# A recommendation tower on one core: ten fields by matmul instead of seven, ids spread by DMA, tower on two tiles at once, everything unrolled

### Which function is being tuned?

```
# 2048 samples, 26 id fields, embedding width 128, all float32
e = stack([tbl_f[ids[:, f]] for f in range(26)], axis=1)       # 2048 x 26 x 128
sd = einsum('bfd,bd->bf', e, dense)                            # dense: 2048 x 128
ss = einsum('bfd,bgd->bfg', e, e); pairs = ss[:, iu, ju]       # 325 pairs, upper triangle
h = concatenate([dense, sd, pairs, dense], axis=1)             # 607 columns
h = relu(h @ W_top1 + b_top1)                                  # 607 x 512
h = relu(h @ W_top2 + b_top2)                                  # 512 x 256
y = h @ W_top3                                                 # 256 x 1
```

### What was edited?

The program is written anew with the same arithmetic. Ten fields are looked up in every block, and sixteen are gathered. The ids of the ten fields arrive in SBUF already spread over the partitions by a DMA that reads the same row for each partition; TensorE spreads none, and the compare reads int32 ids from SBUF, one field (256 columns) at a time, with a ring of three one-hot buffers. Look-ups have their own two PSUM banks. Both layers of the tower work on 256 columns in blocks 0 to 6 and on single tiles in the last. All copies of products out of PSUM are ScalarE's. All ids to gather are loaded at the start. The raw tables pass through buffers that are later `h1T` and `w2`. Every block is unrolled. The host lays out ids, tables (padded to 128 partitions) and the rows of `W_top1` in the order of the new items.

```diff
-    MATMUL_TABLES = (12, 13, 14, 15, 17, 18, 20)
-    L0 = 4
-    PAIRED = 2
-    OH = 3
+LOOKED = (0, 3, 7, 9, 12, 13, 14, 15, 17, 18)
+    QUADS = GF // QUAD
+    UNITS = T * QUADS + 1
+    RING = 3
+    RAW = 2
...
+    def units_after(s, j):
+        if s == 0:
+            return {1: [0], 2: [1], 4: [2], 5: [3], 7: [4], 9: [5, 6]}.get(j, [])
+        if s == S - 1:
+            return {0: [0], 2: [1], 4: [2], 9: [3]}.get(j, [])
+        return {0: [0], 1: [1], 2: [2], 3: [3], 4: [4], 5: [5, 6], 6: [7], 9: [8]}.get(j, [])
...
-        idb = [pb(f"idb{j}", [P, PAIRED, BS]) for j in range(2)]
+        lk = [pb(f"lk{j}", [P, BANK]) for j in range(2)]
         mx = [pb(f"mx{j}", [P, BANK]) for j in range(2)]
...
+            def spread_ids(s, h):
+                f0, f1 = (0, HALF) if h == 0 else (HALF, L)
+                sp.dma_start(ids_b[:, f0:f1, :],
+                             ids_spread[s:s + 1, f0:f1, :].to_broadcast([P, f1 - f0, BS])).then_inc(ids_b_in[h], 16)
...
+            for s in range(1, S):
+                sp.wait_ge(onehot_ok, L * (s - 1) + HALF)
+                spread_ids(s, 0)
+                sp.wait_ge(onehot_ok, L * s)
+                spread_ids(s, 1)
+                sp.wait_ge(turned, UNITS * (s - 1) + DENSE + 1)
+                dense_rows(s)
...
+            for s in range(S):
                 for t in range(T):
+                    for q in range(QUADS):
+                        if s > 0:
+                            pool.wait_ge(turned, UNITS * (s - 1) + place(t, q) + 1)
+                        for f in range(QUAD * q, QUAD * q + QUAD):
+                            n = T * s + t
+                            pool.indirect_dma_start(
+                                rows[:, t, f, :], None, tables[f],
+                                bass.IndirectOffsetOnAxis(ids_g[:, n, f:f + 1], 0)
+                            ).then_inc(rows_in[t][q], 16)
...
             def look_up(s, j):
+                g = L * s + j
+                if g >= 2:
+                    pe.wait_ge(looked_copied, g - 1)
+                pe.wait_ge(onehot_ok, g + 1)
+                looked = lk[g % 2][:, 0:BS]
                 for c in range(VC):
+                    pe.matmul(looked, table_hi[:, j, c, :], onehot[g % RING][:, c, :], start=(c == 0), stop=False)
+                    last_mm = pe.matmul(looked, table_lo[:, j, c, :], onehot[g % RING][:, c, :],
                                         start=False, stop=(c == VC - 1))
                 last_mm.then_inc(looked_up, 1)
...
+            for s in range(S - 1):
+                last = s + 1 == S - 1
+                for j in range(L):
+                    look_up(s + 1, j)
+                    for k in units_after(s + 1, j):
+                        turn(s + 1, k)
+                    if j == 1:
+                        turn_feats(s, 0)
+                    elif j == 2:
+                        turn_feats(s, 1)
+                    elif j == 3:
+                        layer1(s, 0)
+                        layer1(s, 1)
+                    elif j == 4:
+                        layer1(s, 2)
+                        layer1(s, 3)
+                    elif j == 5:
+                        layer2(s, 0)
+                        layer2(s, 1)
...
+                else:
+                    layer3(s)
+                    gram(s + 1, 0)
+                    gram(s + 1, 1)
...
+            def compare_ids(s, j):
+                g = L * s + j
+                dve.wait_ge(ids_b_in[0 if j < HALF else 1], 16 * s + 16)
+                if g >= RING:
+                    dve.wait_ge(looked_up, g - RING + 1)
+                for c in range(VC):
+                    last_op = dve.tensor_scalar(onehot[g % RING][:, c, :], ids_b[:, j, :], row_of[:, c:c + 1], None,
+                                                ALU.is_equal)
+                last_op.then_inc(onehot_ok, 1)
...
+            for j in range(RING):
+                compare_ids(0, j)
+            for j in range(L):
+                table_low(j)
+                if RING <= j + 2 < L:
+                    compare_ids(0, j + 2)
+            dve.wait_ge(w1s_in, 32)
+            dve.tensor_tensor(w1s[:, :], w1s[:, :], w1d, ALU.add).then_inc(w1s_ok, 1)
+            for j in range(RING):
+                compare_ids(1, j)
+            for s in range(S):
+                for t in range(T):
+                    gram_turn(s, t)
+                    feats_of_gram(s, t)
+                if s + 1 < S:
+                    for j in range(RING, L):
+                        compare_ids(s + 1, j)
+                    if s + 2 < S:
+                        for j in range(RING):
+                            compare_ids(s + 2, j)
```

More of the change, by code:

```diff
@@ L1, with slots_of, dlrm_tower_kernel @@
 import concourse.bass as bass
+import numpy as np
 from concourse import mybir
 from contextlib import ExitStack
-def dlrm_tower_kernel(nc, dense, ids, tables, W_top1, b_top1, W_top2, b_top2, W_top3, y):
+P = 128
+T = 2
+QUAD = 4
+LOOKED = (0, 3, 7, 9, 12, 13, 14, 15, 17, 18)
+def slots_of(n_tables):
+    return list(LOOKED) + [f for f in range(n_tables) if f not in LOOKED]
+def dlrm_tower_kernel(nc, dense, ids_gather, ids_spread, small, tables, w1_dense, w1_again, w1_pairs,
+                      b_top1, W_top2, b_top2, W_top3, y):
     fp32 = mybir.dt.float32
     fp32r = mybir.dt.float32r
-    fp16 = mybir.dt.float16
     int32 = mybir.dt.int32
@@ L24, in dlrm_tower_kernel @@
     ACT = mybir.ActivationFunctionType
-    P = 128
     B, D = dense.shape
-    F = len(tables)
-    ITEMS = F + 1
-    N1, N2 = W_top1.shape[1], W_top2.shape[1]
     N = B // P
-    T = 2
     S = N // T
     BS = T * P
-    BANK = 512
+    L = len(LOOKED)
+    GF = len(tables)
+    F = L + GF
+    ITEMS = F + 1
+    VC = small.shape[2]
+    N1, N2 = w1_dense.shape[1], W_top2.shape[1]
+    M1, M2 = N1 // P, N2 // P
+    ZK, ZC = w1_pairs.shape[0], w1_pairs.shape[1]
+    Z = ZK * ZC
+    assert Z == F + F * (F - 1) // 2 and small.shape[0] == P
+    pair_at = [F + f * (F - 1) - f * (f - 1) // 2 for f in range(F)]
     GS = 4
@@ L60, in dlrm_tower_kernel @@
[L60 to L106, removed]
@@ L133, in sem @@
             return ctx.enter_context(nc.semaphore(name))
[L135 to L138, removed]
+        ids_g = sb("ids_g", [P, N, GF], int32)
+        ids_b = sb("ids_b", [P, L, BS], int32)
+        rows = sb("rows", [P, T, GF, D])
         dense_sb = sb("dense_sb", [P, T, D])
@@ L213, in blocks, with dense_rows @@
[L213 to L218, removed]
+        tower_done = sem("tower_done")
+        tower_copied = sem("tower_copied")
+        block = ctx.enter_context(nc.Block())
         @block.sync
         def _(sp):
-            ids_t = ids.rearrange("(p n) f -> p n f", n=N)
             dense_t = dense.rearrange("(p n) d -> p n d", n=N)
[L224 to L227, removed]
+            def spread_ids(s, h):
+                f0, f1 = (0, HALF) if h == 0 else (HALF, L)
+                sp.dma_start(ids_b[:, f0:f1, :],
+                             ids_spread[s:s + 1, f0:f1, :].to_broadcast([P, f1 - f0, BS])).then_inc(ids_b_in[h], 16)
+            def dense_rows(s):
+                sp.dma_start(dense_sb[:, :, :], dense_t[:, T * s:T * s + T, :]).then_inc(dense_in, 16)
+            sp.dma_start(ids_g[:, 0:T, :], ids_gather[:, 0:T, :]).then_inc(ids_first_in, 16)
+            spread_ids(0, 0)
@@ L238, in next_ids @@
[L238 to L248, removed]
+                    spread_ids(0, 1)
@@ L253, in _ @@
                 sp.dma_start(b2[:, :], b_top2.rearrange("(k p) -> p k", p=P)).then_inc(rest_in, 16)
[L255 to L268, removed]
+            for s in range(1, S):
[5 more added lines that the diff above has]
+                dense_rows(s)
+            sp.wait_ge(tower_copied, step(S - 1, "y", 0, T - 1) + 1)
             sp.dma_start(y.rearrange("(p n) c -> p (n c)", n=N), y_sb[:, :]).then_inc(y_out, 16)
@@ L364, in look_up, with turn @@
                                         start=False, stop=(c == VC - 1))
                 last_mm.then_inc(looked_up, 1)
-            def turn(s, first, t, k):
-                n = quads_of(s) * t + k
-                if not (first and n < 2):
-                    pe.wait_ge(turned_copied, fills_before(s) + n - 1)
-                pe.wait_ge(rows_in[t % 2][k], 16 * sum(f < F for f in quad[k]) * (s + 1))
-                if k == QUADS - 1:
-                    pe.wait_ge(dense_in[t], 16 * s + 16)
-                for j, f in enumerate(quad[k]):
-                    src = rows[t % 2][:, place.index(f), :] if f < F else dense_sb[:, t, :]
-                    last_mm = pe.transpose(tp[n % 2][:, j, :], src, ident[:, :])
+            def turn(s, k):
+                u = UNITS * s + k
+                if u >= 2:
+                    pe.wait_ge(turned_copied, u - 1)
+                if k == DENSE:
+                    pe.wait_ge(dense_in, 16 * s + 16)
+                    for t in range(T):
```

(214 more changed lines are left out.)

485 lines of the change are left out of this document (103 added, 382 removed).

### What did one profiled run look like?

One profiled execution on the slowest core, in us unless ns is written; L12 is line 12 of the kernel. 1 busy time (PEld: TensorE's weight loads), 2 busy tenths in 40 slices (PEclk: granted clock), 3 DMA queues, 4 the chain that ended last, 5 costly groups with the idle time before them and its releaser, 6 DMA issues.

```text
span 416.0 us, 15285 instructions
## 1 busy us (share of the span) xinstructions
PE 338.5 (81%) x6256; PEld 316.2 (76%) x6256; DVE 221.0 (53%) x738; ACT 182.5 (44%) x353; POOL 296.0 (71%) x317
## 2 busy tenths in 40 slices
PE   0772769788788979799797979989797979978786
PEld 0661568778687879799797879988797879967686
DVE  1941496806765294906765195905856095811230
ACT  2254352544535444545443454534434454543533
POOL 6777777777777777777777777777777777777500
PEclk9996588999999989989898998989899998989969
DMA  4447712122212212122211212121121212212100
GB/s 111 145 146 202 177 46 70 53 60 59 64 54 57 59 50 66 51 58 56 59 52 56 59 50 64 54 58 53 54 60 53 62 50 60 55 50 54 50 5 1
DMA packets 19008, 27.51 MB, mean 66 GB/s; under 512 B 9984, under 2 KB 12544, under 8 KB 18986
## 3 DMA queue, kind: packets, MB, share of 16 engines
q0 software_dynamic: 9920, 20.34, 17.8%
q1 hardware_dynamic: 9066, 6.84, 5.9%
HBM read 27.15 MB, written 0.01 MB: 65 GB/s over the span
## 4 chain that ended last, share of the span: by engine, by line
POOL 60%; issue 21%; DMA 6%; PE 6%; DVE 5%; POOLq 1%; ACT 1%; SPq 0%; DVEq 0%
POOL rows L293 60%; DMA raw_table<-in_tbl_dram 3%; DVE onehot L690 3%; DMA ids_mm<-in_ids_dram 2%; PE gm L394 2%; PE mx L418 1%; DVE table_lo L674 1%; PE tp L377 1%; DMA rows<-in_tbl_dram,ids_sb 1%; ACT table_hi L535 1%; POOLq L289 0%; DVE feats L722 0%; PE mx L429 0%; PE mx L414 0%; PE idb L339 0%
## 5 line engine op out<-in xcount | busy, mean ns | idle before, releaser
L293 POOL DMA_INDIRECT rows<-in_tbl_dram,ids_sb x310 | 295.3, 952 | 95.9 <-issue 93.9
L690 DVE TENSOR_SCALAR onehot<-idb,row_of 125x512 fp32r<-125x512 f32 (+1 forms) x240 | 147.2, 674 | 90.5 <-PE idb L339 77.1
L362 PE MATMUL mx<-onehot,table_hi 125*128 125x256 f32 x424 | 114.8, 307 | 8.6 <-DVE onehot L690 7.3
L363 PE MATMUL mx<-onehot,table_lo 125*128 125x256 f32 x424 | 109.5, 294 | 0.0
L552 ACT ACTIVATE eT<-tp 128x512 f32<-128x512 f32 (+2 forms) x116 | 87.9, 822 | 39.3 <-PE tp L377 38.2
L362 PEld LDWEIGHTS mx<-onehot,table_hi 125*128 125x128 f32 x424 | 86.0, 203 | 10.9 <-issue 9.6
L377 PE MATMUL tp<-ident,rows 128*128 128x128 f32 x310 | 53.7, 299 | 43.6 <-DMA rows<-in_tbl_dram,ids_sb 38.0
L363 PEld LDWEIGHTS mx<-onehot,table_lo 125*128 125x128 f32 x424 | 86.5, 204 | 0.0
L377 PEld LDWEIGHTS tp<-ident,rows 128*128 128x128 f32 x310 | 38.1, 153 | 49.1 <-issue 48.4
L394 PE MATMUL gm<-eT 128*32 128x27 f32 x4096 | 57.3, 201 | 8.8 <-issue 6.4
L394 PEld LDWEIGHTS gm<-eT 128*32 128x32 f32 x4096 | 48.1, 116 | 18.9 <-issue 10.2
(11 more groups left out here) (28 smaller groups left out, 132.0 us busy)
## 6 DMA issues: line engine op xcount, KB each, us to landing
rows<-in_tbl_dram,ids_sb POOLq DMA_INDIRECT x310, 2.5
raw_table<-in_tbl_dram SPq DMA_DIRECT2D x7, 500.0 KB
dense_sb<-in_r_dense_features_dram SPq DMA_DIRECT2D x16, 64.0 KB, 2.0
w<-in_W_top_dram SPq DMA_DIRECT2D x1, 702.0 KB
w<-in_W_top_dram SPq DMA_DIRECT2D x1, 512.0 KB
ids_sb<-in_ids_dram SPq DMA_DIRECT2D x16, 13.0 KB
w1s<-in_W_top_dram SPq DMA_DIRECT2D x1, 256.0 KB, 4.7
w1d<-in_W_top_dram SPq DMA_DIRECT2D x1, 256.0 KB, 7.6
```

The costliest lines, as they stand in the source:

```text
L293: pool.indirect_dma_start(rows[t % 2][:, place.index(f), :], None, tables[f], bass.IndirectOffsetOnAxis(ids_sb[:, t, f:f + 1], 0)).then_in ...
L362: pe.matmul(looked, table_hi[:, j, c, :], onehot[q % OH][:, c, h, :], start=(c == 0), stop=False)
L363: last_mm = pe.matmul(looked, table_lo[:, j, c, :], onehot[q % OH][:, c, h, :], start=False, stop=(c == VC - 1))
L690: dve.tensor_scalar(onehot[q % OH][:, c, 0:in_pair(q), :], idb[q % 2][0:VP, 0:in_pair(q), :], row_of[:, c:c + 1], None, ALU.is_equal).then ...
```

### How fast was the old version?

| what | value |
|---|---|
| time, median of three | 418.08 us |
| span of the profiled execution | 416.0 us |
| mean granted TensorE clock, share of full | 0.922 |
| TensorE busy (matmuls) | 338.5 us, 81% |
| GpSimd busy | 296.0 us, 71% |
| VectorE busy | 221.0 us, 53% |
| ScalarE busy | 182.5 us, 44% |
| chain that ended last | GpSimd 60%, issue 21%, DMA 6%, TensorE 6%, VectorE 5% |
| start of two neighbouring gathers in a stretch without waits | 119.56 and 120.81 us |
| last gather's landing begins | 388.08 us |
| `table_lo` on VectorE, mean of one | 1219 ns |
| `table_hi` on ScalarE, mean of one | 1056 ns |
| PSUM to SBUF copies of four turned fields on ScalarE, mean of one | 1088 ns |
| 8 compares of 125x512 in the chain | 5.27 us |
| VectorE, last tile: `gram_i` begins, last of 26 feature copies begins | 403.17 and 406.25 us |

### Faster or slower?

Change in run time: +4.6%.

The changed kernel took 437.54 us (median of four runs, 436.46 to 437.97) beside 418.26 us for the kernel before in the same comparison: ratio 1.0455, interval 1.0437 to 1.0472. It is 19 us slower; the forecast was 380 us, 38 us faster.

A forecast was written before the change was run, and what follows sets the result against it. GpSimd bounds the kernel before, TensorE the changed one at about 44 us a block: 60 us to the end of block 0's products, 308 for seven more blocks and 13 behind give 381, stated as 380 us, range 366 to 398.

The forecast's parts named there:

- GpSimd stops being the limit, 40.2 us of gathers per block: GpSimd in a middle block: 32 gathers instead of 38, 40.2 us instead of 47.7, 321 us in total, no longer the limit.
- TensorE becomes the limit with 42.7 us of work per block: TensorE per block at full clock: look-ups 19.5 us, turns 3.5, tower 11.7, products 6.1, turning features and layer 3 1.9.
- Waits and lower clock make it about 44 us: TensorE per block: waits before the products and stretches at the lower clock raise 42.7 us to about 44 us.
- VectorE stays below with 38.5 us: VectorE per block: compares of ten fields 32 us, at 0.40 us each, plus two times 3.2 us of transpose and feature copies.
- The start takes 60 us: Start of the kernel: ten tables through two raw buffers take 44 us; products of block 0 end at about 60 us.
- Seven more blocks of the same length: Blocks after block 0: seven more, 308 us together at about 44 us each.
- 13.4 us behind the last products: End of the kernel: 13.4 us still follow the last products, as in the profile before (416.0 minus 402.61).
- The strongest way to be slower: Ring waits between compares and look-ups put VectorE and TensorE in series: block 50 us, total 423 us; chance of slower 0.06.

### Why was the prediction wrong?

**Main cause.** TensorE became the limit, as forecast, and then did not get its instructions fast enough. In the unrolled program the eight fills of products (a fill is what goes into one PSUM bank, 64 records in the trace) stand in a row, and their 1024 instructions stall after every 256: 5.43 us of gaps in the products of one block, 27.6 us between 70 and 380 us. Each of these gaps ends 1.2 to 1.6 us after a packet of instructions has landed. The gaps also cost clock: the look-ups behind the products of that block run at 1.2 GHz for 5.31 us, and between 70 and 380 us the clock was at that level for 51.2 us. The products took 13.2 us where 6.1 were counted, and blocks 1 to 6 took 48.8 us each. With nothing but layer 2 and layer 3 of the tower (and their copies) moved between the fills the kernel took 415.1 us instead of 437.5. That takes away the loss against the kernel before (418.3 us) and brings almost none of the gain that was forecast. With half of the product matmuls left out it took 383.6 us, 54 us less for some 21 us of plain work. With every second copy of products given back to VectorE the gaps kept their places and their sum (5.39 us), and the kernel took 443.8 us, so they are no waits for PSUM banks. When TensorE's program was put in a loop, one pass ran all 512 records in 7.77 us without a gap, under the same waits, and no packet of instructions was fetched in it.

Of the 54 us by which the span missed the forecast (434.7 against 381) the middle blocks are 29, the start 9, the last block 14 and the end 2.

In the Trainium skill, the page "Runtime: NRT & Kernel Launch", section "Instruction fetch mechanics", states that the program is fetched in blocks of 256 instructions. By that the trace agrees: 128 records with their weight loads between gaps, wandering by 12 or 13 records from block to block. The page also says that the cost of crossing a block is mostly hidden; here it was 0.6, 1.9, 1.5 and 1.4 us at the four crossings in the products of one block, and the measurement decides.

**Step by step.**

- "GpSimd stops being the limit, 40.2 us of gathers per block": right. With half of the products gone a block took 40.8 us, which is near that floor.
- "TensorE becomes the limit with 42.7 us of work per block": right in size. The block from 201.61 to 251.66 us lasts 50.05 us. Take off 5.43 us of gaps, half of the 5.31 us at half clock, and 1.6 us by which the products' matmuls exceed 6.1, and 40.4 us are left. Most of the difference is the tower, forecast at 11.7 us for layers 1 and 2, without a saving from 256 columns: by the starts of their matmuls they take 9.8 us.
- "Waits and lower clock make it about 44 us": the step that failed. It was 48.8 us. The sum priced the products at 0.76 us a fill, read where each fill stood between longer matmuls and in a loop whose instructions were not fetched again (no packet from 134.57 to 379.71 us); nothing was put down for eight in a row in code that is passed only once, and only 1.3 us a block for waits and clock together. Measured were 4.6 us of gaps a block and 8.5 us a block at the lower level of the clock. Over six blocks this is 29 us of the miss. With layers 2 and 3 between the fills, and so the gaps cut to 10.1 us, a block took 44.9.
- "VectorE stays below with 38.5 us": right that it stays below. Its compares cost less than counted (196.5 us over 640, 0.31 us each against 0.40), and it waits 76.0 us for look-ups.
- "The start takes 60 us": it took 69.3, 9 us of the miss. The products of block 0 began at 51.8 us; in them are 5.0 us of gaps (4.05 and 0.92 us, the same kind) and 2.9 us of waits for ScalarE's copies. The start is still 2.8 us shorter than before.
- "Seven more blocks of the same length": the last took 57.6 us, 14 us of the miss. The tower works on two tiles at once and so runs a block behind: block 7 has both tiles of block 6 and then its own first tile, three tiles where the kernel before has two. That is one tower more, 5.9 us by the records of the kernel before, and three look-ups more, 5.9 us; together they are about the 11.4 us by which block 7 is longer than before. This is read from the traces and wasn't tried, and the sums may meet by luck: the stretch also holds 3.2 us of gaps in the products and 3.3 us of waiting for VectorE's features, and the kernel before has waits of its own there.
- "13.4 us behind the last products": 15.0 us, counted from the last transpose, where the kernel before has 12.8; the other 2 us of the miss.
- The strongest way to be slower, VectorE and TensorE in series with a block of 50 us and 423 us in all, had nearly the right length of a block and the wrong reason: between 70 and 380 us TensorE waits for no compare at all.

**What stays open.** With TensorE's program in a loop, and for that with PSUM banks and one-hot buffers chosen by the place in the block, the kernel took 459.9 us. Unrolled, but with the same choice of banks and buffers, it took 452.4 us. So the loop did not bring back what unrolling took and cost 7.5 us more: a jump back that had to fetch cost 4.87 and 2.27 us, the body was fetched again in every second pass, and its instructions came in 43 packets, while the loop of the kernel before needed 18. Why that body stays and this one does not is not known. Nor is all of the 15 us by which the choice of banks and buffers alone made the kernel slower. With TensorE unrolled in the kernel before nothing changed (418.1 us, ratio 1.0012, interval 0.9985 to 1.0039), so unrolling alone is not the cause; here it took the fills in a row and TensorE as the limit. How the time of a fetch depends on other transfers was not tried.

### What carries over to other kernels?

When GpSimd is relieved and TensorE becomes the limit, count its instructions and not only its time: a run of many short matmuls in code that is passed once can ask for 256 instructions in 2 us and get them in 3.5. Put longer matmuls between the short ones: here it was worth 22 us of 437. A gap called issue that returns after the same number of instructions, and wanders with the length of the block, is one of delivery, not of a semaphore; the times of the instruction queue's packets settle it. A price read in a loop, with other work between, does not hold for the same instructions unrolled and in a row.

### What did the runs show of the hardware?

- Back to back, a stretch of 256 TensorE instructions came every 3.45 to 3.73 us (starts at 203.59, 207.32, 210.87 and 214.32 us), though its matmuls took about 2 us. Of such a period 1.1 to 1.3 us passed before the next packet started, 0.9 to 1.1 us until it had landed, and 1.3 to 1.5 us more until TensorE went on. Look-ups, 32 instructions in 1.95 us, had only 0.7 us of such gaps between 70 and 380 us, all together.
- After 5.43 us of gaps spread over 13 us the granted clock was 0.68 in the products and 0.50 for the next 5.31 us. With layers 2 and 3 in between it was 1.00 over the same stretch of that block.
- A loop body can stay with the engine from pass to pass (18 packets for the kernel before, 49 when unrolled) or in every second pass only (43 for the new one in a loop), and the jump back into the body that was fetched again cost 7.1 us.
- One compare of 128x256 from int32 in SBUF took 0.31 us, against 0.40 us from float32 in PSUM.
